# Context transposes moved from TensorE to DMA, and the last weight flips and batch 1's context scales moved to later tiles, in a fused cross-attention and mixture feed-forward kernel

**Profile.** The page is one execution under the profiler, slowest core; times in us unless marked ns, Lnnn a source line. Parts: engine busy times, 40 slices in busy tenths (PEclk is TensorE's granted clock), DMA queues, the critical chain, the costliest instruction groups (busy, mean ns, idle before and its releaser), DMA issues.

```text
span 585.3 us, 7951 instructions
## 1 busy us (share of the span) xinstructions
PE 539.1 (92%) x2624; PEld 257.8 (44%) x2624; DVE 393.6 (67%) x1123; ACT 242.8 (41%) x357; POOL 200.5 (34%) x236
## 2 busy tenths in 40 slices
PE   0359979789999999999999999999999999999997
PEld 0124434334544444454444444444444444444445
DVE  6977888788766577858574777768474757563322
ACT  4687885552524232342434242343433333423310
POOL 2431052443713126544413135634414131411110
PEclk9999999989999999999999999999999999999999
DMA  8724521011212413102113212111132111111110
GB/s 282 274 90 143 179 92 28 18 29 45 55 37 47 116 36 91 37 27 55 36 29 98 65 38 54 37 47 45 28 63 29 41 50 29 45 28 36 29 36 19
DMA packets 61657, 37.49 MB, mean 64 GB/s; under 512 B 48688, under 2 KB 49456, under 8 KB 61616
## 3 DMA queue, kind: packets, MB, share of 16 engines
q1 hardware_dynamic: 61616, 36.98, 23.4%
HBM read 21.24 MB, written 4.19 MB: 43 GB/s over the span
## 4 chain that ended last, share of the span: by engine, by line
PE 73%; DVE 9%; issue 3%; ACT 2%; POOL 1%; DVEq 0%
PE up L1032 29%; PE gate L1032 29%; PE even L1062 9%; PE odd L1014 2%; DVE x L1317 1%; DVE part L1409 1%; PE even L954 1%; PE odd L954 1%; DVE before L1356 1%; DVE gate_up L1532 1%; DVE down_lo L1532 1%; DVE ctx_m L1239 0%; PE up L1089 0%; PE gate L1089 0%; PE odd L1074 0%
## 5 line engine op out<-in xcount | busy, mean ns | idle before, releaser
L1032 PE MATMUL gate<-gate_up,zT_hi 128*128 128x512 f16 x592 | 177.0, 381 | 0.1
L1032 PE MATMUL up<-gate_up,zT_hi 128*128 128x512 f16 x592 | 177.1, 381 | 0.0
L731 ACT ACTIVATE silu<-gate,w_back 128x512 f32<-128x512 f32 x74 | 50.8, 687 | 170.4 <-PE gate L1032 169.5
L1032 PE MATMUL gate<-gate_up,zT_lo 128*128 128x512 f16 x296 | 112.9, 381 | 0.0
L1032 PE MATMUL up<-gate_up,zT_lo 128*128 128x512 f16 x296 | 112.7, 381 | 0.0
L1409 DVE SCALAR_TENSOR_TENSOR part<-up,coef,silu 128x256 f32<-128x256 f32 x126 | 55.0, 478 | 49.0 <-PE up L1032 40.6
L1032 PEld LDWEIGHTS gate<-gate_up,zT_hi 128*128 128x128 f16 x592 | 57.9, 100 | 65.2 <-issue 1.4
L589 POOL TENSOR_TENSOR hid<-hid,part 128x256 f32<-128x256 f32 x47 | 34.6, 736 | 148.2 <-DVE part L1409 148.2
L1032 PEld LDWEIGHTS up<-gate_up,zT_hi 128*128 128x128 f16 x592 | 57.0, 98 | 62.3 <-issue 1.1
L573 POOL TENSOR_TENSOR gain<-var,minus_half 128x1 f32<-128x1 f32 x16 | 11.3, 703 | 131.8 <-DVE neg_mean L1331 131.8
L1032 PEld LDWEIGHTS up<-gate_up,zT_lo 128*128 128x128 f16 x296 | 29.1, 98 | 35.3 <-issue 0.8
(11 more groups left out here) (211 smaller groups left out, 840.5 us busy)
## 6 DMA issues: line engine op xcount, KB each, us to landing
ctx_in<-in_ctx SPq DMA_DIRECT2D x16, 256.0 KB, 4.0
x_in<-in_x SPq DMA_DIRECT2D x16, 256.0 KB, 2.9
out<-y_out SPq DMA_DIRECT2D x15, 256.0 KB, 2.2
stage<-in_L_ffn_w_gate SPq DMA_DIRECT2D x2, 1024.0 KB, 8.0
stage<-in_L_ffn_w_up SPq DMA_DIRECT2D x2, 1024.0 KB, 5.1
stage<-in_L_ffn_shared_w_gate SPq DMA_DIRECT2D x1, 1024.0 KB, 8.7
stage<-in_L_ffn_shared_w_up SPq DMA_DIRECT2D x1, 1024.0 KB, 9.8
ctx_qT<-in_L_ffn_w_up SPq DMA_DIRECT2D x1, 1024.0 KB, 12.9
```

The costliest lines, as they stand in the source:

```text
L731: nc.scalar.activation(silu[:, k % 2, :], gate_ps[k % 2][:], ACT.Silu, scale=w_back[:, n:n + 1] if t else 1.0 / LN_GAIN).then_inc(silu_don ...
L1032: mm = nc.tensor.matmul(ps[:], zT[a][:, t % 2, kc, :], wgu[:, n - 1 + i, w, kc, :], start=(m == 0), stop=(m == 3 * KC - 1))
```

**Old kernel.**

- median of the runs: 588.35 us
- profiled execution: its own time: 587.09 us
- its span: 585.3 us
- TensorE busy: 539.1 us, 92%
- VectorE busy: 393.6 us, 67%
- ScalarE busy: 242.8 us, 41%
- GpSimd busy: 200.5 us, 34%
- granted TensorE clock, mean: 0.994

**Reference program.**

```python
# attention part: layer norm, 1x128 fp8 quantisation of x, 128x128-block fp8 quantisation of ctx
xq = quant_dequant_act_1x128(layernorm(x))
wq = quant_dequant_weight_128x128(ctx)            # scale: max |ctx| of each 128x128 block / 448
x  = x + einsum('emk,enk->emn', xq, wq)
# feed-forward part, on xt = layernorm(x), 2048 tokens
probs = softmax(xt @ w_router); topk_p, topk_idx = top_k(probs, 4)
basis = silu(gate) * up                           # gate, up: (T, 8, 256) from xt @ w_gate, xt @ w_up
mixed = einsum('tek,tki->tei', mix[topk_idx], basis)
out   = einsum('teh,te->th', mixed @ w_down, coeff)
out  += (silu(xt @ shared_w_gate) * (xt @ shared_w_up)) @ shared_w_down
return x + out
```

**Modification.** It does three things.

- The transposes of context tiles 4 to 15 are DMA transposes on SyncE's queue, straight into ctx_qT. TensorE's and ScalarE's parts of them (turn_ctx, keep_ctx) are gone for these tiles. round_ctx(c) waits for the DMA of tile c - 2, and attend(t, 0) for the DMAs of its batch.
- flip_w and spread_w of groups 4 and 5 go from pair32(3) to the first two pairs of tile 1, with lane_w and scales_w; sum_w(DOWN) goes into tile 1; lo_w(DOWN) goes ahead of largest(2).
- max_ctx of batch 1 goes to the end of tile 1 on VectorE; flip_ctx(1) and spread_ctx(1) go from pair(1, 3) to the first two pairs of tile 2; lane_ctx(1), scales_ctx(1) and scale_ctx(4 to 7) follow into tile 2, and so do the masks and roundings, behind them.

```diff
+            def turn_ctx(c):
+                b, k = c // NB, c % NB
+                if c == NB:
+                    wait_ready(sp, DOWN)
+                sp.wait_ge(ctx_round_pool, CTX_ROUNDS * (c - 1))
+                sp.dma_start_transpose(ctx_qT[:, b, :, k * P:(k + 1) * P], ctx_q[:, c % 2, :]).then_inc(ctxT_in[c % 2], 16)
...
+                early, late = ctx_turns(t)
+                if t % NB == 2 and t > 2:
+                    early, late = late[:1], late[1:]
+                for c in early:
+                    turn_ctx(c)
                 if 2 <= t + 1 < TILES:
                     turn_z(t + 1)
+                for c in late:
+                    turn_ctx(c)
                 if 3 <= t + 2 < TILES:
                     turn_x(t + 2)
...
-                if c >= 2:
+                if c >= NB + 2:
+                    pool.wait_ge(ctxT_in[c % 2], 16 * ((c - NB) // 2))
+                elif c >= NB:
                     pool.wait_ge(turned0, turn_of(HI, "ctx", c - 2) + 1)
...
-                for c in early:
-                    round_ctx(c)
                 if t % NB == 1 and 0 < b < B - 1:
...
                     rstd_of(t + 2)
+                for c in early:
+                    round_ctx(c)
                 for c in late[:1]:
...
-            sum_w(DOWN)
             exps(1)
             split_w(8)
...
                 keep_weight(t)
+                if t == 1:
+                    sum_w(DOWN)
                 h_hi(t - 1)
...
                 silus(t, 0)
+                if t == 2:
+                    for c in range(NB, 2 * NB):
+                        scale_ctx(c)
...
-            pair32(3, {0: lambda: route(1), 1: lambda: flip_w(4), 4: lambda: spread_w(4), 5: lambda: flip_w(5)})
-            spread_w(5)
+            pair32(3, {0: lambda: route(1)})
...
                 if t == 1:
-                    shared[2] = lambda: turn_x(2)
+                    shared[0] = lambda: turn_x(2)
+                    shared[5] = lambda: flip_w(4)
+                if t == 2:
+                    shared[3] = lambda: flip_ctx(1)
...
+                if t == 1:
+                    zero[0] = lambda: [spread_w(4), coefs(1)]
+                    zero[4] = lambda: flip_w(5)
+                    zero[7] = lambda: spread_w(5)
+                if t == 2:
+                    zero[1] = lambda: spread_ctx(1)
```

More of the change, by code:

```diff
@@ L250, in build @@
         xT_in = sem("xT_in")
+        ctxT_in = [sem(f"ctxT_in{i}") for i in range(2)]
         zT_in = [sem("zT_hi_in"), sem("zT_lo_in")]
@@ L305, in uses0 @@
                 front = t + 1 < TILES
[L306 to L310, removed]
+                out += [("coef", t)] + [("weight", t + 1)] * front
             return out
@@ L319, in uses1 @@
             out = lane("ctx", 0) + lane("w", 0) + [("x", 0)] + lane("w", 1) + [("x", 1)]
-            out += lane("w", 2) + lane("w", 3) + [("z", 1)] + lane("w", 4) + lane("w", 5)
+            out += lane("w", 2) + lane("w", 3) + [("z", 1)]
             for t in range(1, TILES):
-                front, first = t + 1 < TILES, lane("ctx", 1) if t == 1 else []
-                out += [("x", 2)] * (t == 1) + first
+                if t == 1:
+                    out += [("x", 2), ("flip_w", 4), ("spread_w", 4)] + lane("w", 5) + lane("ctx", 1)
                 if ctx_lanes_in(t):
@@ L812, in _ @@
                 front, ahead = t + 1 < TILES, t + 2 < TILES
-                early, late = ctx_turns(t)
                 if t == 1:
@@ L834, in _ @@
                     split_w(DOWN)
[L835 to L842, removed]
                 if not front:
@@ L946, in attend @@
                         pe.wait_ge(kept1, turn_of(LO, "x", t) + 1)
-                    pe.wait_ge(kept0, turn_of(HI, "ctx", t // NB * NB + NB - 1) + 1)
+                    if t >= NB:
+                        for i in range(2):
+                            pe.wait_ge(ctxT_in[i], 8 * NB * (t // NB))
+                    else:
+                        pe.wait_ge(kept0, turn_of(HI, "ctx", NB - 1) + 1)
                     wait_at(pe, down_read, t - 2)
@@ L1163, in _ @@
                     down(s)
[L1164 to L1169, removed]
+                pair(t, 1)
                 third = {}
                 second = {6: lambda: route(u)} if front else {}
[L1172 to L1183, removed]
                 if lanes_now:
@@ L1624, in _ @@
                 combine(s, 3)
-                for c in early:
-                    mask_ctx(c)
                 if t == 2:
                     finish(0)
+                if t == 1:
+                    lane_chain = lane_w(4)
                 hid_chain = scale_h(s)
+                if t == 2:
+                    ctx_chain = lane_ctx(1)
                 if front:
@@ L1645, in _ @@
                     stats(t + 2)
+                if t == 2:
+                    scales_ctx(ctx_chain, 1)
                 coefficients(t)
                 combine(t, 0)
+                for c in early:
+                    mask_ctx(c)
                 if t > 1:
@@ L1656, in _ @@
                     combine(1, 1)
-                    for c in range(NB, 2 * NB):
-                        max_ctx(c)
                 if b == 0:
@@ L1683, in _ @@
                     pick(top_chain, u)
+                if t == 1:
+                    for c in range(NB, 2 * NB):
+                        max_ctx(c)
             part_half(0)
```

39 lines of the change are left out of this document (9 added, 30 removed).

**Effect.** The kernel now needs 1.1% less time.

The changed kernel takes 581.19 us, median of four runs (580.07 to 583.26), beside 588.29 us (586.7 to 589.03) for the kernel before on the same chip: ratio 0.9889, 95% interval 0.9865 to 0.9913. Forecast was 583.0 us. Its profiled execution took 581.68 us with a span of 579.9, against 587.09 and 585.3 before.

A forecast was written before the change was run, and what follows sets the result against it. TensorE's instructions bound the kernel behind 134 us, waits for VectorE ahead of it. Gains of 4.7, 0.44 and 1.8 make 6.9 us, less 1.7 for one clock fall 5.2: from 588.35 to 583.0 us, range 579.5 to 588.5.

The forecast's parts named there:

- Part 1: Tiles 2 and later: twelve context transposes of 0.22 us leave TensorE, 2.6 us, all counted whole.
- A3: Last attention matmul of tile 3, called T in the prediction: forecast at 132.0 us against 139.23 before.
- ScalarE loses twelve copies, worth nothing: ScalarE's copies of the twelve context transposes go; claimed gain nothing, because ScalarE idles there anyway.
- Part 2: Flips of weight groups 4 and 5 go to tile 1: combine(0,3) 2.8 us earlier, VectorE's tile 1 1.4 us early.
- Part 3: Batch 1's context scales, moved into tile 2: route(3) at 149.6 us after a 3.0 us stop, 4.7 us early.
- The mask contention: Tile 2: VectorE's masks of context tiles 4 and 5 collide with GpSimd's rounding; 1 us put in.
- The further pass: By the shared-port rule mask 5 waits out one more full GpSimd pass; route(3) at 150.9 us if it ends last.
- One fall of the clock, 1.7 us: Behind the flip of context scales or route(3): one clock fall costs 1.7 us, leaving 5.2 of 6.9 us.
- The rival of a clock that stays up and a z(3) that is not late: Up to route(3): whole 6.9 us gained, 581.4 us, down to 579.5; chance 0.23.
- The rival in which the stops only move: Up to tile 2: VectorE's work remains, gain shrinks to 1.9 us, 586.4 us, or 587.3; chance 0.22.
- The slow rival: Tile 2: SyncE's queue becomes the bound, z(3) waits behind two transposes; 4.9 us slower, 593.3 us; chance 0.10.
- The sum: 4.7 us at route(3), 0.44 and 1.8 for later transposes: 6.9 us, or 5.2 with one clock fall.

The follow-up runs named there:

- without part 3: Changed kernel with batch 1's context maxima, flip, scales and scalings back in tile 1, down_lo behind the search: 582.91 us, ratio 0.9907 to the kernel before; again 582.4 us.
- part 1 alone: Kernel before with only the twelve context transposes moved to SyncE's DMA queue; flips, maxima and scales as before: 584.1 us against 588.26, ratio 0.9929.
- both edits: Changed kernel, in tile 2 SyncE issues ctx 4 and 5 behind z(3), ScalarE scales ctx 6 and 7 behind norm2(3): 578.78 us, ratio 0.9842 to before.

**Why the prediction was right, and where not.**

- **Part 1, 12 x 0.22 us: right.** 0.9 us between A3 and A4, and 2.8 behind A4, of which the copies are 1.0 and so the transposes 1.8; the DMA transposes cost nothing in tiles 5, 6, 9 and 10.
- **"ScalarE loses twelve copies, worth nothing": wrong, by 1.0 us.** This is the step that failed. Busy time was judged, and the place in the queue was not. The earlier trace rows named the late attention step, but its cause was not followed back to the copy; moving one copy gives the same 1.0 us.
- **Part 2: right.** combine(0,3) at 86.54 (86.4), combine(1,1) at 109.05 (109.0); 1.5 to 1.6 us, as VectorE's 1.4 said. The three small stops came (0.51, 0.91, 1.55 for 0.7, 1.0, 1.7).
- **Part 3: right in its mechanism.** down_lo ready at 116.4 (116.0) after 2.04 us (1.9); A3 132.56 (132.0); z_hi issued 13.9 us after it (13.8), route(3) 17.75 (17.6) after it, at 150.31 (149.6) behind 3.13 us (3.0). The reason given, z(3) queued behind ctx 4 and 5, was tested by moving the one and the other: right, and ScalarE's 4.8 us beside it are without effect as long as the order stands. The maxima ended at 123.53 (123.5), but the wait of 1.7 us at the flip is there only when the clock stays up, and is 1.10 us then.
- **The mask contention.** The masks of tiles 4 and 5 took 3.1 us instead of 1.7, so 1.4 where 1.0 was put in. z_lo(3) suffered too (1.77 us beside GpSimd, 0.68 without part 3). The further pass by the rule of the Trainium skill, page "SBUF — State Buffer", section "Who interferes with whom", which gave 150.9, did not come on top: the second step of mask 5 took 1.38 us beside GpSimd's pass, and that was the only wait for a rounding pass in the two masks. GpSimd's rounding ended 12.54 us after A3 where 12.4 were forecast without a further one.
- **One fall of the clock, 1.7 us: right in the profiled executions**, where it lies behind route(3) as argued. It is absent in 4 of 13, which are about 2 us faster. There was a second fall in two of the three profiled executions, behind the wait at down(0): forecast as absorbed, it cost 0.4 us.
- The rival of a clock that stays up and a z(3) that is not late holds by half: the clock stayed up in 4 of 13 executions, but z(3) was late in all three profiled ones (3.13 us). The rival in which the stops only move has a grain in it: of A3's 6.9 us, 4.1 net are given back before A4. The slow rival did not occur: its two transposes, of ctx 4 and 5, landed 2.4 and 2.5 us after their issue.
- **The sum.** 6.9 - 1.7 + 1.0 = 6.2 was to be expected with the failed step mended; the marks show 5.6 (route(3) comes 76.34 us after route(1) where 75.82 was forecast, 0.4 of it for the fall at down(0)) and the medians 7.1, 6.3 and 7.5 in three sets of runs. That the profiled execution took 581.68 us, with 581.9 forecast for it, is thus in part luck: the 1.0 us left out for the copies and the 0.5 too little before route(3) go opposite ways. And 583.0 against the median of 581.19 is 1.8 us off, by the copies and by what the medians hold more than the marks.

**What to carry to other kernels.**

When work leaves an engine that is idle anyway, look at what stands behind it in that engine's program: an instruction that waits for another engine holds up everything queued after it, and its removal, or one moved line, can be worth more than its duration. Before moving a transfer onto a queue in order, list what it is put ahead of, and ask whether that is needed sooner; here the order of two lines was worth 2.7 us in the medians, 1.7 of it a fall of the clock that no longer came. Time won ahead of a bound reappears as a wait, so count from mark to mark, not from stop to stop.

**What was not expected of the hardware.**

- The same stop brings a fall of the granted clock in one execution and none in another: 1.74 us (fell) and 1.75 (did not) in tile 0, 2.04 at down(0) (fell in six of the profiled executions, stayed up in two), 2.44 and 3.38 (stayed up) with the copy moved, where 2.44 and 1.71 fell before and 2.44 stayed up and 3.40 fell with part 1 alone. No length of a single stop decides it in these traces.
- In these executions a fall cost what the next wait did not take up: nothing for the two of the kernel before, 0.4 us behind down(0), 1.6 to 1.7 behind the flip in tile 0 and behind route(3).
- Most context transposes landed as fast as that of x: in the changed kernel the median of the twelve is 2.5 us from issue to landing, against 2.4. But ctx 6, issued at 149.3 behind z_lo, took 4.5 us, one of the next batch, issued at 272.2, took 4.1, and with both edits ctx 5 took 4.1. In the changed kernel none of these shows in TensorE's stops. Why they were late no run shows.

```profile
L472 SPq DMA_TRANSPOSE ctx_qT<-ctx_q x12: 1188/1208/1268, 143.9 to 403.9; - x12
DMA to landing us min/median/max: 2.4/2.5/4.5
```
